# A layer norm's weight and bias applied to the router's and the experts' weights instead of the rows

## What was changed

Layer 1's rows z are no longer multiplied by ln_g and offset by ln_b. The normalised rows go on as they are; the router's weights become ln_g times rW, its bias gains ln_b times rW (two matmuls), the experts' W1 are multiplied by ln_g as they are split into float16 parts, and b1 gains ln_b times W1 (eight one-column matmuls per expert).

```diff
--- before.py
+++ after.py
@@ -1276,6 +1276,7 @@
             self.wt = self.sb(ctx, T + "wt", [P, 2, TILES])
             self.owner = self.sb(ctx, T + "owner", [P, XT], I32)
             self.lg = self.sb(ctx, T + "lg", [P, TILES, EXPERTS])
+            self.lnc = self.sb(ctx, T + "lnc", [P, 2, DC]) if layer else None
             with ExitStack() as inner:
                 self.zh = self.sb(inner, T + "zh", [P, TILES, WIDE], F16)
                 self.meta = self.zh[:, :, 2 * D:WIDE].bitcast(F32)
@@ -1325,6 +1326,7 @@
             sq1, ss1, sq2, ss2, root, rt_ch, s2_ready, hi1, lo1, hi2, lo2, ch, sqrt1_done = (
                 sem(n) for n in ("sq1", "ss1", "sq2", "ss2", "root", "rt_ch", "s2_ready", "hi1", "lo1", "hi2", "lo2", "wch", "sqrt1_done"))
             sent, wt_set = self.sent, sem("wt_set")
+            shifted_b1, b1_set = sem("shifted_b1"), sem("b1_set")
             GT = TILES // 4
             with nc.Block() as block:
                 @block.gpsimd
@@ -1364,6 +1366,8 @@
 
                             e = 2 * r + par
                             sp.wait_ge(lo1, e + 1)
+                            if not normed:
+                                sp.wait_ge(shifted_b1, e + 1)
                             load1(e + 2, par)
                             sp.wait_ge(lo2, e + 1)
                             load2(e + 1)
@@ -1380,7 +1384,12 @@
                             for i in range(2 if normed else 0):
                                 act.wait_ge(ss2, 2 * e + i + 1)
                                 nc.scalar.activation(sq[i], st1[par].rearrange("p c n -> p (c n)")[:, i * HS:(i + 1) * HS], ACT.Square).then_inc(sq1, 1)
-                            nc.scalar.activation(self.w1[:, bass.ds(e, 1), :, 0, :].rearrange("p a c n -> p (a c) n"), st1[par], ACT.Copy).then_inc(hi1, 1)
+                            if normed:
+                                nc.scalar.activation(self.w1[:, bass.ds(e, 1), :, 0, :].rearrange("p a c n -> p (a c) n"), st1[par], ACT.Copy).then_inc(hi1, 1)
+                            else:
+                                for c in range(DC):
+                                    hi = nc.scalar.activation(self.w1[:, bass.ds(e, 1), c, 0, :].rearrange("p a n -> p (a n)"), st1[par][:, c, :], ACT.Copy, scale=self.lnc[:, 0, c:c + 1])
+                                hi.then_inc(hi1, 1)
                             act.wait_ge(w2_in, 16 * e + 16)
                             for i in range(2 if normed else 0):
                                 act.wait_ge(ss1, 2 * e + i + 1)
@@ -1399,6 +1408,15 @@
                 @block.tensor
                 def _(pe):
                     if not normed:
+                        with pe.Fori(0, EXPERTS // 2) as r:
+                            for par in range(2):
+                                e = 2 * r + par
+
+                                pe.wait_ge(w1_in[par], 16 * r + 16)
+                                for m in range(NH):
+                                    for c in range(DC):
+                                        mm = nc.tensor.matmul(pss[:, bass.ds(e * NH + m, 1)], st1[par][:, c, m * P:(m + 1) * P], self.lnc[:, 1, c:c + 1], start=(c == 0), stop=(c == DC - 1))
+                                mm.then_inc(shifted_b1, 1)
                         return
                     pe.wait_ge(ones_set, 1)
                     pe.sem_inc(root, 2)
@@ -1433,7 +1451,13 @@
                             w1e = lambda w: self.w1[:, bass.ds(e, 1), :, w, :].rearrange("p a c n -> p (a c) n")
                             w2e = lambda w: self.w2[:, bass.ds(e, 1), :, w, :].rearrange("p a c n -> p (a c) n")
                             dve.wait_ge(hi1, e + 1)
-                            nc.vector.tensor_tensor(w1e(1), st1[par], w1e(0), ALU.subtract).then_inc(lo1, 1)
+                            if normed:
+                                nc.vector.tensor_tensor(w1e(1), st1[par], w1e(0), ALU.subtract).then_inc(lo1, 1)
+                            else:
+                                for c in range(DC):
+                                    lo = nc.vector.scalar_tensor_tensor(out=w1e(1)[:, c, :], in0=st1[par][:, c, :], scalar=self.lnc[:, 0, c:c + 1], in1=w1e(0)[:, c, :],
+                                                                        op0=ALU.mult, op1=ALU.subtract)
+                                lo.then_inc(lo1, 1)
                             dve.wait_ge(hi2, e + 1)
                             nc.vector.tensor_tensor(w2e(1), st2, w2e(0), ALU.subtract).then_inc(lo2, 1)
                             if normed:
@@ -1444,6 +1468,11 @@
                                 dve.wait_ge(rt_ch, 2 * e + 2)
                                 s2e = self.s2[:, bass.ds(e, 1), :].rearrange("p a n -> p (a n)")
                                 nc.vector.tensor_tensor(s2e, s2e, rt[:, par, :], ALU.mult).then_inc(s2_ready, 1)
+                    if not normed:
+                        dve.wait_ge(shifted_b1, EXPERTS)
+                        b1 = self.b1[:, :, :].rearrange("p e m -> p (e m)")
+                        nc.vector.tensor_tensor(b1, b1, pss[:, 0:EXPERTS * NH], ALU.add).then_inc(b1_set, 1)
+                        dve.wait_ge(b1_set, 1)
                     if normed:
                         dve.wait_ge(ss1, 2 * EXPERTS)
                         nc.vector.tensor_copy(sum1[:, :, :].rearrange("p c n -> p (c n)"), pss[:, 0:2 * EXPERTS * NH]).then_inc(sum_ready, 1)
@@ -1468,7 +1497,9 @@
             KINDS = (2, 3, 1) if twice else (2, 3)
             NORMS = 2 if twice else 1
             rows = sb("rows", [P, len(KINDS), B, D])
-            lnr = sb("lnr", [P, 2, D]) if twice else None
+            raw_gw = sb("raw_gw", [P, DC, EXPERTS]) if twice else None
+            bcol = sb("bcol", [P, DC, P]) if twice else None
+            bcol_set, gw_set = sem("bcol_set"), sem("gw_set")
             ones = sb("gones", [P, P])
             gg = sb("gg", [P, EXPERTS])
             gsq = sb("gsq", [P, DC, EXPERTS])
@@ -1503,6 +1534,12 @@
             unit = lambda b, k, behind: unit_at(b, k, behind, PER)
             FINAL = NORMS
 
+            def z_is_ready(eng, n):
+                if twice:
+                    eng.wait_ge(normed[1], HT * n + HT)
+                else:
+                    eng.wait_ge(z_ready[0], n + 1)
+
             def run(eng, slot):
                 for b in range(2):
                     for k in range(PER):
@@ -1548,7 +1585,7 @@
 
                 @block.sync
                 def _(sp):
-                    sp.dma_start(self.gw[:, :, :], d["L1_ffn_rW" if twice else "L0_gateT"].rearrange("(c p) e -> p c e", p=P)).then_inc(small_in, 16)
+                    sp.dma_start((raw_gw if twice else self.gw)[:, :, :], d["L1_ffn_rW" if twice else "L0_gateT"].rearrange("(c p) e -> p c e", p=P)).then_inc(small_in, 16)
                     sp.dma_start(self.gb[:, :], d["L1_ffn_rb" if twice else "L0_ffn_gate_b"].partition_broadcast(P)).then_inc(small_in, 16)
                     sp.dma_start(self.b1[:, :, :], d[f"L{layer}_b1c"]).then_inc(small_in, 16)
                     if not twice:
@@ -1556,8 +1593,9 @@
                     for j, kind in enumerate(KINDS):
                         sp.dma_start(rows[:, j, :, :].rearrange("p b d -> p (b d)"), self.mod_d[layer, kind, :, :].rearrange("b d -> (b d)").partition_broadcast(P)).then_inc(rows_in, 16)
                     if twice:
-                        sp.dma_start(lnr[:, 0, :], d["L1_ffn_ln_g"].partition_broadcast(P)).then_inc(lnr_in, 16)
-                        sp.dma_start(lnr[:, 1, :], d["L1_ffn_ln_b"].partition_broadcast(P)).then_inc(lnr_in, 16)
+                        with nc.allow_non_contiguous_dma(reason="norm columns"):
+                            for j, n in enumerate("gb"):
+                                sp.dma_start(self.lnc[:, j, :], d[f"L1_ffn_ln_{n}"].rearrange("(c p) -> p c", p=P)).then_inc(lnr_in, 16)
                     sp.dma_start(ids[:, :], d["c_meta"]).then_inc(ids_in, 16)
                     with sp.Fori(0, B) as b:
 
@@ -1596,7 +1634,7 @@
                                     nc.scalar.activation(zs[:, i, h, t, :], src, ACT.Identity, bias=shift[:, i, h, t:t + 1], scale=rstd[:, i, h, t:t + 1]).then_inc(normed[i], 1)
                         if u := at(b, k, FINAL):
                             n, h, _ = u
-                            act.wait_ge(z_ready[NORMS - 1], n + 1)
+                            z_is_ready(act, n)
                             nc.scalar.activation(self.zh[:, bass.ds(HT * n, HT), 0:D], zs[:, NORMS - 1, h, :, :], ACT.Copy).then_inc(hi_done, 1)
                             for t in range(HT):
                                 act.wait_ge(tr_done, HT * n + t + 1)
@@ -1614,11 +1652,18 @@
                         for c in range(DC):
                             mm = nc.tensor.matmul(pgs[:, 0:EXPERTS], ones[:, :], gsq[:, c, :], start=(c == 0), stop=(c == DC - 1))
                         mm.then_inc(gss_done, 1)
+                    else:
+
+                        pe.wait_ge(bcol_set, DC)
```

(20 more changed lines are left out.)

## The program it belongs to

```python
def _L1_ffn_ref(x, ln_g, ln_b, rW, rb, W1, b1, W2, b2):
    z = _layernorm(x, ln_g, ln_b)                    # (x - mu) * rsqrt(var + 1e-5) * g + b
    logits = jnp.einsum('bth,he->bte', z, rW) + rb
    probs = jax.nn.softmax(logits, axis=-1)
    topv, topi = jax.lax.top_k(probs, TOP_K)
    ...
    hid = jax.nn.gelu(jnp.einsum('bth,ehf->btef', z, W1) + b1, approximate=False)
    outs = jnp.einsum('btef,efh->bteh', hid, W2) + b2
    mixed = jnp.sum(outs * w[..., None], axis=2)
    return x + mixed
...
h = _layernorm(x, axis=-1) * (1 + cb) + sb
x = x + gb * _L1_ffn_ref(h, L1_ffn_ln_g, L1_ffn_ln_b, L1_ffn_rW, ...)
```

## Where the time went without the edit

| what | us |
|---|---|
| median of three runs | 2384.62 |
| lowest and highest | 2379.22 and 2397.62 |
| the profiled execution's own time | 2392.65 |
| its span in the trace | 2390.0 |

### Profiler output for the unedited kernel

The page is one execution under the profiler, slowest core; times in us unless marked ns, Lnnn a source line. Parts: engine busy times, 40 slices in busy tenths (PEclk is TensorE's granted clock), DMA queues, the critical chain, the costliest instruction groups (busy, mean ns, idle before and its releaser), DMA issues. The chain is left out here.

```text
span 2390.0 us, 50078 instructions
## 1 busy us (share of the span) xinstructions
PE 1815.2 (76%) x13676; PEld 1187.8 (50%) x13677; DVE 1516.3 (63%) x4216; ACT 1105.4 (46%) x2280; POOL 1074.5 (45%) x1147
## 2 busy tenths in 40 slices
PE   4995888766588999999496899989987141078884
PEld 2773444355576888888362223333225131067673
DVE  3654878377455666666385888888835784145553
ACT  2662556444463444444371567666763442133331
POOL 0443878502662555555184122222210234758785
PEclk8996767675668999999796799999978555589997
DMA  4234445020663555555455122222100114477776
GB/s 149 97 128 146 146 147 155 17 90 2 234 208 72 79 71 76 79 75 70 120 187 171 62 73 73 73 74 73 37 1 23 43 36 153 150 117 121 116 118 133
DMA packets 271646, 238.64 MB, mean 100 GB/s; under 512 B 129532, under 2 KB 230436, under 8 KB 270916
## 3 DMA queue, kind: packets, MB, share of 16 engines
q1 hardware_dynamic: 229604, 157.93, 24.7%
q0 software_dynamic: 41568, 78.74, 16.0%
q10 hardware_dynamic: 320, 0.16, 0.0%
HBM read 115.27 MB, written 104.69 MB: 92 GB/s over the span
## 5 line engine op out<-in xcount | busy, mean ns | idle before, releaser
L1028 ACT ACTIVATE a_probs<-a_pst 128x512 f32<-128x512 f32 (+3 forms) x928 | 419.5, 525 | 241.8 <-PE a_pst L880 240.9
L1950 PE MATMUL m_ph<-m_zh,m_w 128*128 128x256 f16 x2808 | 323.4, 275 | 125.7 <-DMA m_meta<-xs_d 125.6
L1964 PE MATMUL m_py<-m_w,m_zh 128*128 x2808 | 328.3, 277 | 39.7 <-DVE x_res L2021 38.6
L1950 PEld LDWEIGHTS m_ph<-m_zh,m_w 128*128 x2808 | 275.9, 99 | 162.6 <-issue 127.6
L1927 POOL DMA_INDIRECT x_d<-x_res,m_meta x156 | 258.2, 1655 | 214.6 <-DVE x_res L2024 163.5
L1964 PEld LDWEIGHTS m_py<-m_w,m_zh 128*128 128x128 f16 x2808 | 273.9, 99 | 86.1 <-issue 48.7
L974 POOL TENSOR_SCALAR_AFFINE_SELECT a_probs<-a_probs 128x512 f32<-128x512 f32 x256 | 163.2, 637 | 299.4 <-ACT a_probs L1028 297.8
L892 PE MATMUL a_pacc<-a_probs,a_V 128*32 128x128 f32 (+5 forms) x2688 | 272.7, 483 | 10.3 <-POOL a_probs L976 4.8
L880 PE MATMUL a_pst<-a_Qs,a_Ks 50*128 50x192 f16 (+5 forms) x1344 | 233.5, 321 | 57.3 <-ACT a_probs L1028 31.7
L857 PE MATMUL a_pmx<-a_Ks,a_Qs 48*128 48x192 f16 (+4 forms) x1280 | 238.5, 332 | 47.9 <-DMA a_V<-v_d 36.8
L940 DVE TENSOR_REDUCE a_mx<-a_pmx 128x1 f32<-128x512 f32 (+2 forms) x320 | 197.1, 657 | 38.8 <-PE a_pmx L857 24.1
(11 more groups left out here) (213 smaller groups left out, 2794.1 us busy)
## 6 DMA issues: line engine op xcount, KB each, us to landing
xs_d<-a_zero POOLq DMA_DIRECT2D x26, 780.0 KB, 4.2
v_d<-p_vt SPq DMA_DIRECT2D x16, 1024.0 KB, 4.7
parts_d<-p_part SPq DMA_DIRECT2D x64, 256.0 KB, 2.5
a_V<-v_d SPq DMA_DIRECT2D x32, 512.0 KB, 3.9
a_Qs<-parts_d SPq DMA_DIRECT2D x192, 64.0 KB, 2.2
a_Ks<-parts_d SPq DMA_DIRECT2D x192, 64.0 KB, 2.2
x_d<-x_res SPq DMA_DIRECT2D x8, 1024.0 KB, 6.2
x_res<-L_w1T SPq DMA_DIRECT2D x8, 1024.0 KB, 5.6
```

The costliest lines, as they stand in the source:

```text
L1028: nc.scalar.activation(probs[:, (hg * NV + v) % NPB, h:h + per, q0:q1], src, ACT.Exp, scale=HD ** -0.5 / QK_SCALE ** 2).then_inc(exp_done, 1)
L1950: mm = nc.tensor.matmul(ph[:, (G * par + g) % 4, q * ROWS:(q + 1) * ROWS], self.w1[:, bass.ds(e, 1), c, wp, m * P:(m + 1) * P].rearrange(" ...
L1964: mm = nc.tensor.matmul(py[:, a, 0:D], hh[:, par, m, hp, a * P:(a + 1) * P], self.w2[:, bass.ds(e, 1), m, wp, :].rearrange("p a n -> p (a ...
```

## Expected

VectorE was taken to rule the input stage of layer 1's experts, with ScalarE waiting for its multiply and add. From 2384.6 us, gains of 18.5 and an added 2.5 gave 2368.6; predicted 2368 us, range 2356 to 2381.

## On the chip

The kernel now needs 0.59% less time.

| | before | changed |
|---|---|---|
| median of 17 runs, us | 2391.53 | 2376.94 |
| lowest to highest, us | 2376.20 to 2397.62 | 2370.97 to 2383.23 |

The ratio is 0.9941 with a 95% interval of 0.9928 to 0.9953: 14.6 us less, 0.6% faster.

A forecast was written before the change was run, and what follows sets the result against it.

The forecast's parts named there:

- The steady part: Input stage of layer 1's experts: dropping the multiply and add gains 2.4 us in each of six halves, 14.5 us.
- The drain: End of the input stage: the add took 3.25 us beside GpSimd's product, ScalarE idled 4.65 us; about 4 us go.
- The eighth half's pair: Input stage, last half: its multiply and add ran behind ScalarE's transposed copies, so dropping them gives nothing.
- The start: Input stage's start: VectorE waits for the norm's columns, then four small multiplies, two matmuls and a bias add 2.5 us.
- The weight stage: Behind the input stage: 30 us of slack hides the new copies, differences and matmuls; costs nothing, at most 1 us.
- The strongest way to be slower: Expert tiles: one-column matmuls make TensorE's granted clock of 0.92 fall by a tenth, giving 25 us back: about 2393 us.

## Review

### Why the prediction was right

The forecast was 2368 us from 2384.6, 16 us less; measured were 14.6 us less, from 2391.5 to 2376.9. The change of time, its place and its causes were as forecast. Two terms were off and partly made up for each other: in the experts' input stage 17.15 us were gained, not 18.5, and 1.81 us added, not 2.5, so that 15.3 us were left where 16 were forecast. The absolute time lies 9 us above the likeliest value, 7 of them because the kernel before has a median of 2391.5 over its 17 runs and not the 2384.6 of its first three. The range of 2356 to 2381 us, wider than the whole gain, holds it.

The main cause: in the experts' input stage of layer 1, VectorE did a multiply and an add of 1.2 us each, for every half of 512 rows, between the moments of the second norm and the shift that ScalarE waited for. Without them that stage took 114.4 us instead of 129.7. With a spare multiply and add put back in the same place, on data that nobody reads, it took 130.8 us and the kernel 2389.0, against 2389.2 for the kernel before in the same series. That this was not the saving of VectorE's work as such is shown by 19 us of spare one-input work, seven moments operations for every half. In the pair's place it lengthened the stage of the changed kernel by 13.3 us. Ahead of the first norm's reciprocal, where VectorE had been idle 2.2 us per half once the pipeline was full, it lengthened it by 1.8 us.

- The steady part, forecast as six halves of 2.4 us, 14.5 us in all. It gave 14.7: 12.3 us in the five full slots, 2.45 each, and 2.4 for the sixth half's pair. About 1 us of ScalarE's idleness was left (0.96 us in the sixth half's slot), as forecast.
- The drain, where the seventh half's pair had stood 2.09 + 3.25 us beside GpSimd's work, forecast as about 4 us. It gave 2.5, and this is the term that was mis-sized. VectorE did come to its reciprocal 4.2 us earlier, but the shift behind it then met GpSimd's product and took 1.89 us instead of 0.16. The forecast had seen that GpSimd's products still overlap VectorE's small operations, and had put no price on it.
- The eighth half's pair, forecast as worth nothing, though it took 1.23 + 3.04 us. From ScalarE's last normalisation to the end of the stage it was 13.27 us before and 13.28 after.
- The start, forecast at 2.5 us for four multiplies, two matmuls and a bias. The first moments began 2.0 us later (1859.23 against 1857.19 us), and 1.8 us were left of that at the third half. With the pair left out and nothing folded the stage was 1.8 us shorter than in the changed kernel, and with folding and pair together it was 1.0 us longer than before.
- The weight stage, forecast as free. 28.6 us of one-column matmuls were added, and two small copies and differences took the place of each large one of W1; the stage took 94.2 us against 95.0. GpSimd's 64 scatters fill it: the last was issued 28 us after VectorE's last operation. Folding alone, with the pair kept, left the kernel's time unchanged (ratio 1.0005, 0.9991 to 1.0020).
- The strongest way to be slower was that the one-column matmuls would lower TensorE's granted clock in the experts' tiles. It did not occur: the clock was 0.93 there against 0.91, and the tiles took 295.8 us against 294.7.

That VectorE's and GpSimd's operations held each other up agrees with the Trainium skill, page "SBUF — State Buffer", section "Who interferes with whom": a VectorE operation with two inputs in SBUF contends with a GpSimd operation that reads SBUF, the one that starts first keeps the shared ports for its whole length, and VectorE operations with one input (outside certain modes) stay clear. The traces agree: the two-input add took 3.25 us beside GpSimd instead of 1.22, GpSimd's product 3.32 instead of 2.35 and the tiny two-input shift 1.9 instead of 0.16, while seven one-input moments operations took 2.35 to 2.38 us together, with GpSimd beside them or not. In one slot of the changed kernel the one-input reciprocal took 0.18 us in the middle of GpSimd's product, and the two-input shift right behind it ended only when the product did (1937.18 against 1937.17 us). No run here changed the number of inputs alone.

### What to carry to other kernels

In a pipeline of engines, price work that is dropped or added by the wait that ends last behind its place: 2.4 us of VectorE's time per half were worth 2.45 us ahead of the operation that ScalarE waited for and nothing measurable per half in VectorE's pause (one-input work of the same length; it cost 1.8 us in all, in the filling and the drain). So a changed order might bring what less work brings; no run here tried it with the real pair. Count slots, and count filling and draining apart, since what was hidden or stretched there differs from the steady slots. Before work is moved into a pause, look at what GpSimd does meanwhile: where both of its operations lay beside the pause, two-input work took 6.4 us for 2.4, one-input work its own length. The same holds for what is left when work goes: taken out in the drain, 5.3 us of VectorE's time gained 2.5, because the next small two-input operation met GpSimd instead.

### What the runs showed of the hardware that I had not expected

A pause of 2.2 us per half on VectorE had no room for a spare multiply and add, two-input work of 2.4 us: the stage grew by 16.2 us (2.0 per half), as much as with the same work in the place of the dropped pair. One or both of GpSimd's products of the slot lay beside it; the add took 3.0 to 3.3 us in seven of the eight halves, the multiply 3.15 in three. The size of an operation doesn't matter for that: the shift on 4 numbers per partition, 0.16 us by itself, took up to 2.3 us. And the bias's 64 one-column matmuls in fp32, which the trace shows as 128 matmuls and 128 weight loads of 128x128, 28.6 us of TensorE's time at a granted clock of 0.50, ran beside 64 indirect scatters without lengthening them (66.8 us of GpSimd's time in that stage against 67.5 before).
